# A two-layer decoder: three reorderings, in a state-space block and in latent attention

### Which function is being tuned?

```python
# state-space block, on layernorm(x)
x_in, z = split(x @ W_in)
xc = silu(causal_conv(x_in) @ pw_kernel + conv_bias)
x_dbl = xc @ W_x                                  # 16 + 8 + 8 low-rank columns
delta = softplus(x_dbl[..., :16] @ W_dt + b_dt)
Bm, C = x_dbl[..., 16:24], x_dbl[..., 24:]
h = exp(delta * A) * h + delta * Bm * xc          # a scan over the rows, for 8 states
y = (sum_n(C * h) + xc * D) * silu(z)
x = x + y @ W_out
...
# latent attention, on x after five blocks (16 heads of 8 columns)
scores = Q[..., :8] @ K.T / sqrt(8)
ao = softmax(scores) @ V
mla_out = concat(ao, zeros) @ o_w + o_b           # goes to the router and the experts
```

### What does the change do?

`cast_parts` becomes `cast_first`, issued ahead of softplus, and `cast_second`, issued within softplus behind its third chunk. VectorE makes the last state's read-out ahead of the next group's delta. In latent attention VectorE divides the heads of batch `t - 3` ahead of the first half of the maxima of batch `t`.

```diff
-            def cast_parts(g):
+            def cast_first(g):
 
                 for k in range(2):
                     reuse(act, row_done[k], use_of_row(g, k, N - 1) + 1) if not (isinstance(g, int) and g < 0) else None
                 act.wait_ge(row_read[0], use_of_low(g + 1) + 1)
                 act.activation(low_parts[:, :], low[0:3 * LOW, :], ACT.Copy).then_inc(parts_cast, 1)
+
+            def cast_second(g):
+
                 act.wait_ge(split, 2 * (g + 1) + 1)
                 act.activation(low_parts[0:2 * LOW, :], rest[:, :], ACT.Copy).then_inc(parts_cast, 1)
 
@@ -572,6 +575,8 @@
                     bank = front(g, DELTAS + m)
                     act.activation(above[:, m, :], bank[:, 0:T], ACT.Relu, bias=b_dt[:, m:m + 1])
                     act.activation(soft[:, m, :], bank[:, 0:T], ACT.Abs, bias=b_dt[:, m:m + 1]).then_inc(front_read[(DELTAS + m) % 2], 1)
+                    if m == 2:
+                        cast_second(g)
@@ -614,8 +619,8 @@
                     if n == 6:
+                        cast_first(g)
                         softplus(g)
-                        cast_parts(g)
@@ -629,8 +634,8 @@
             read_low(-1)
+            cast_first(-1)
             softplus(-1)
-            cast_parts(-1)
@@ -700,10 +705,9 @@
                     if n + 1 < N:
                         make_drive(g, n + 1)
-                    elif not final:
-                        make_delta(g + 1)
                     make_read_out(g, n)
                 if not final:
+                    make_delta(g + 1)
                     make_drive(g + 1, 0)
@@ -2096,11 +2100,10 @@
             def step(t, g, k, last_group):
                 par = k % 2
-                if has(t):
-                    find_max(t, 0)
                 if has(t - 3):
                     divide(t - 3, 1 - par)
                 if has(t):
+                    find_max(t, 0)
                     find_max(t, 1)
                     read_values(t, par)
```

### What does the profiler show before the change?

One profiled execution on the slowest core, in us unless ns is written; L12 is line 12 of the kernel. 1 busy time (PEld: TensorE's weight loads), 2 busy tenths in 40 slices (PEclk: granted clock), 3 DMA queues, 4 the chain that ended last, 5 costly groups with the idle time before them and its releaser, 6 DMA issues. The chain is left out here.

```text
span 3148.2 us, 60127 instructions
## 1 busy us (share of the span) xinstructions
PE 2729.9 (87%) x20702; PEld 1773.1 (56%) x20703; DVE 2000.7 (64%) x4542; ACT 1522.9 (48%) x2982; POOL 464.0 (15%) x482
## 2 busy tenths in 40 slices
PE   7788888996789999999876689999999887869994
PEld 3344444443456766677765357777776544456662
DVE  2588888888557777777554457777776444563334
ACT  2565656554146666666442146666665233202222
POOL 0000000000210000000033110100100122224441
PEclk9899999997989999999877789999999899969997
DMA  4000000000100000000000100000000300002125
GB/s 109 0 1 0 0 0 0 0 1 0 34 16 20 20 20 20 20 20 15 1 14 1 38 16 20 24 20 20 24 20 6 121 13 14 13 17 64 62 63 162
DMA packets 57937, 80.70 MB, mean 26 GB/s; under 512 B 8880, under 2 KB 47058, under 8 KB 57490
## 3 DMA queue, kind: packets, MB, share of 16 engines
q1 hardware_dynamic: 51778, 62.69, 6.9%
q0 software_dynamic: 6048, 16.52, 1.7%
HBM read 63.59 MB, written 15.60 MB: 25 GB/s over the span
## 5 line engine op out<-in xcount | busy, mean ns | idle before, releaser
L1116 DVE CUSTOM_DVE_ANT_0 xa_h_scores<-xa_h_score_bank,xa_h_added 112x375 f32<-112x375 f32 x1024 | 518.0, 544 | 148.5 <-PE xa_h_score_bank L1051 133.5
L1210 ACT ACTIVATE xa_h_probs<-xa_h_scores,xa_h_negmax 112x375 f32<-112x375 f32 x1024 | 561.4, 600 | 0.9 <-DVE xa_h_negmax L1123 0.6
L1063 PEld LDWEIGHTS xa_h_turn_bank<-keep_ident,xa_h_probs 112*125 112x125 f32 x3072 | 398.8, 190 | 91.2 <-DVE xa_h_probs_t L1130 22.2
L1063 PE MATMUL xa_h_turn_bank<-keep_ident,xa_h_probs 112*125 112x112 f32 x3072 | 438.6, 280 | 8.7 <-DVE xa_h_probs_t L1130 8.5
L1130 DVE COPY xa_h_probs_t<-xa_h_turn_bank 125x448 f32<-125x448 f32 x512 | 319.0, 623 | 150.8 <-PE xa_h_turn_bank L1063 137.5
L1216 ACT ACTIVATE xa_h_probs_t<-xa_h_turn_bank 125x448 f32<-125x448 f32 x256 | 138.6, 541 | 304.5 <-PE xa_h_turn_bank L1063 304.5
L464 PE MATMUL mb_y_bank<-mb_read_out,keep_ident 128*128 128x448 f32 x512 | 231.2, 600 | 25.6 <-DVE mb_read_out L666 25.6
L659 DVE TENSOR_TENSOR_SCAN mb_state<-mb_decay,mb_drive 128x1792 f32<-128x1792 f32 x64 | 248.6, 3884 | 2.1 <-ACT mb_decay L593 2.1
L1051 PE MATMUL xa_h_score_bank<-xa_h_keys,xa_h_queries 32*112 32x375 f32 x2048 | 231.8, 522 | 11.3 <-DVE xa_h_row_max L1116 10.7
L1076 PEld LDWEIGHTS xa_h_sums_bank<-xa_h_probs_t,xa_h_values 125*32 125x32 f32 x6144 | 142.0, 110 | 154.3 <-DVE xa_h_probs_t L1130 149.2
L1076 PE MATMUL xa_h_sums_bank<-xa_h_probs_t,xa_h_values 125*32 125x112 f32 x6144 | 202.7, 265 | 14.6 <-issue 7.0
(11 more groups left out here) (341 smaller groups left out, 4241.6 us busy)
## 6 DMA issues: line engine op xcount, KB each, us to landing
xa_context<-in_ctx_t SPq DMA_DIRECT2D x64, 375.0 KB, 3.1
lm_w<-in_m_w SPq DMA_DIRECT2D x16, 512.0 KB, 9.8
lm_e_wide<-lm_result_rows SPq DMA_DIRECT2D x8, 896.0 KB, 9.2
keep_x<-in_x SPq DMA_DIRECT2D x4, 896.0 KB, 15.4
lm_latent_rows<-lm_rows SPq DMA_DIRECT2D x8, 448.0 KB, 3.2
out_x<-keep_x SPq DMA_DIRECT2D x8, 448.0 KB, 5.9
xa_mask_raw<-in_key_mask SPq DMA_DIRECT2D x1, 1312.5 KB
mb_f_pw<-in_pw SPq DMA_DIRECT2D x1, 1024.0 KB
```

Source lines behind the costliest of these rows:

```text
L1063: last = pe.transpose(turn_bank[(par + kc) % 2][0:KP, g * S:(g + 1) * S], probs[par][:, g, kc * KP:(kc + 1) * KP], keep.ident[0:S, 0:S])
L1116: dve.tensor_tensor_reduce(scores[par][:, g, :], score_bank[g][0:S, 0:SK], added[s][:, :], 1.0, -BIG, ALU.add, ALU.max, row_max[par][:, g: ...
L1210: act.activation(probs[par][:, g, :], scores[par][:, g, :], ACT.Exp, bias=negmax[s][:, G * c + g:G * c + g + 1]).then_inc(probs_ready, 1)
```

### How fast was the old version?

| | |
|---|---|
| median of 3 runs | 3149.69 us (3149.64 to 3155.45) |
| the profiled execution, its span | 3149.95 us, 3148.2 us |
| granted TensorE clock, mean of the span | 0.922 |
| TensorE matmul busy | 2729.9 us (87%) |
| VectorE busy | 2000.7 us (64%) |
| ScalarE busy | 1522.9 us (48%) |
| GpSimd busy | 464.0 us (15%) |

### What did the forecast say?

The prediction took TensorE's waits to bound both stages: for the split at state-space group ends and for divided heads in latent attention. From 3149.7 us it took 41 and 39, giving 3070 us, range 3050 to 3092.

### Faster or slower?

The kernel now needs 2.6% less time.

The changed kernel takes 3071.3 us (median of 4 runs, 3070.51 to 3073.5) against 3152.57 us for the kernel before in the same session: a ratio of 0.9743, 95% interval 0.9726 to 0.9760. The medians differ by 81.3 us. The profiled executions have spans of 3148.2 us before and 3071.7 us after, 76.5 us less.

| stretch (us) | before | after | difference |
|---|---|---|---|
| start to the end of the state-space block | 820.24 | 785.75 | -34.5 |
| from there to the first maxima of latent attention | 1677.16 | 1677.33 | +0.2 |
| latent attention, first maxima to first row of the experts | 286.28 | 242.88 | -43.4 |
| experts, to the end | 364.5 | 365.7 | +1.2 |

The account below looks back on a forecast made before the run.

Parts of the forecast that it names:

- its two terms: State-space block, 41 us saved over six boundaries, first boundary and start; latent attention, 39 us saved over 29 steps.
- The main cause, latent attention: Latent attention: TensorE waits 43.9 us in all, almost all for divided heads, because division queues behind the maxima.
- The term: Latent attention: division first starts 1.41 us sooner; 1.35 us saved in each of 29 steps, 39 us.
- the maxima moved back would cost nothing: Latent attention: the maximum moved back still ends under the weighing and the next projection.
- The state-space block: At a group's end: TensorE stands 6.31 us for the split; with the cast ahead, spread and projection start about 6 us earlier.
- the 5.5 us forecast: State-space block: saving taken for each of six boundaries, with VectorE's work ending at about 371 to 372 instead of 377.17.
- GpSimd's disturbance of VectorE: State-space block: GpSimd will disturb some VectorE work of the seventh state; no separate size given.
- The start and the first boundary: State-space block: about 4 us saved at each; the first boundary has no projection.
- The cost that did not come: State-space block: both casts, 0.56 us each, lie inside softplus and push delta back by up to 1.1 us.
- The rival: Both stages: second releasers are as late, casts and GpSimd's disturbance add 2.5 us at eight boundaries, 3170 us; slower 0.02.

### Why was the prediction right in its sum and off in two terms?

The prediction was 3070 us, the measurement 3071.3. Both waits were the right ones, but that the sum came so close is partly luck, as its two terms missed in opposite directions: 41 us were forecast for the state-space block, the traces show 34.5; 39 us for latent attention, the traces show 43.4. The largest single cause of the gain is the division moved ahead in latent attention, 43.4 of the 76.5 us between the profiles; the casts moved ahead of and into softplus come second.

**The main cause, latent attention.** The step was that TensorE's weighing waits for the divided heads only because VectorE, in program order, takes a maximum of 1.09 us first. With the division ahead of the maxima and nothing else changed, the kernel took 3106.3 us instead of 3149.8, 43.5 us less, and the stage 242.8 us instead of 286.3. The term was mis-sized: it was 1.35 us for each of 29 steps, from the time by which VectorE could start the division sooner, while TensorE's own waits for the heads sum to 45.3 us in 30 waits, 1.51 us each, of which 1.7 us are left. TensorE's idle time in the stage fell by 40.6 us; the other 2.75 us are matmuls that run shorter, the granted clock over the stage being 0.98 instead of 0.96, which the sum did not have. In two other profiles the unchanged stage took 289.1 and 289.2 us instead of 286.3, all of it in longer matmuls, so this part is no larger than what the stage's matmuls vary between profiles. That the maxima moved back would cost nothing held: in the step shown the first half runs from 2590.65 to 2591.73 us, beside the weighing (2590.88 to 2591.85), and TensorE's next matmuls follow without a wait.

**The state-space block.** The step was that TensorE's spread, and the projection and last sum behind it, wait 6.31 us for a split that starts only behind softplus. With the casts ahead and inside softplus, and the read-out and the division left as they were, the kernel took 3121.9 us, and the block ended 30.9 us sooner. With the read-out alone moved it took 3149.1 us, no change: TensorE still waited 5.89 us for the split. On top of the casts, the read-out (and the division, which lies behind the block) brings 3.55 us net: 14.0 us off the seven boundaries, 6.0 of them at the first, where with the casts alone the last sum waited 6.29 us for the read-out; and 10.6 us given back, 5.8 between a group's first and third scans and 4.8 in the last group.

From the last scan of a group to the first of the next, 6.48 us were saved at the boundary shown, more than the 5.5 us forecast. The step that failed is the assumption that nothing is given back around it. Counted from a group's first scan to the first of the next, the six groups that end in a boundary with a projection saved 27.7 us, not 33: the first and the last of them took 5.7 and 6.6 us off, but the four between only 3.8 to 3.95, as 6.48 - 0.84 - 1.70 = 3.94 shows.

- 0.84 us is GpSimd's disturbance of VectorE ahead of the last scan, a read-out of 2.85 us instead of 2.02, which the prediction named and did not price.
- 1.70 us were not foreseen. TensorE, no longer held up, runs ahead into the next group's gates and stands there 2.57 us, because ScalarE may not overwrite the gates before VectorE has used the old ones. The granted clock then falls to 0.50 (1.2 GHz; 0.82 as the mean over 9.6 us), the eight matmuls behind the wait take 4.97 us instead of 3.27, which is the whole 1.70 us, and the third scan starts late. With the gating put ahead of the 0.75 us of statistics, the wait at the same boundary was 2.18 us, the clock 1.00, and the block ended 10.7 us sooner than with the change alone (the kernel took 3060.9 us, against 3071.3 in another session). Why the clock falls behind one stand and not behind another stays open: at the boundary into the first looped group TensorE stood 3.52 us in both kernels, with a clock of 1.00 in the changed kernel and of 0.82 with the gating moved.

The start and the first boundary, taken as 4 us each, gave 4.7 and 6.3. The last group, which the sum left out, took 92.3 us instead of 88.1, with TensorE at a granted clock of 0.82 instead of 0.93 from the last scan to the block's end. With the casts alone it took 87.6 us, so it does not come from them by themselves; no run isolates why the clock falls there.

**The cost that did not come.** Both casts inside softplus were to push delta back by up to 1.1 us. They did not: from the row copy of the last state to the end of the logarithm it was 11.33 us before and 11.13 us after. The second cast fits into a stretch where ScalarE had waited 0.73 us for TensorE's products. The rival, that every wait has a second releaser as late and the kernel ends at 3170 us, fell: the casts alone brought 27.9 us and the division alone 43.5. At one place its mechanism was right for each move by itself: the first boundary took 20.71 us before, 20.74 with the casts alone, where the last sum waited 6.29 us for the read-out, 19.97 with the read-out alone, where the spread waited 6.88 us for the split, and 14.75 with both.

### What carries over to other kernels?

Where an engine works in program order, look for short work that another engine waits for (a cast of 0.57 us, a division of 1.1 us) and which stands behind long work that nobody waits for yet; moving it ahead costs the same engine time and can take the whole wait away. Where two such pieces hold the same wait, moving either alone shows almost nothing (0.0 and 0.7 us at the first boundary here), and moving both shows the gain (6.0 us). Size the gain from the waiting engine's own waits, not from what the other engine does in between. An engine that is let go earlier meets its next wait sooner: read what releases that one, since behind a stand there TensorE's clock can fall and give part of the gain back (1.70 of 6.48 us here).

### What did the runs show of the hardware?

GpSimd and VectorE hold each other up, and either can be the one that pays. At the boundary shown of the changed kernel, GpSimd's second subtraction starts 0.02 us ahead of the last scan and takes 1.02 us; the scan takes 4.75 us instead of 3.88. At the first boundary the scan starts first, by 0.26 us (173.43 and 173.69): it keeps 3.88 us and the subtraction takes 4.44 us. In the run with the gating moved, at the boundary shown, the two start 0.02 us apart as in the first case, yet the scan keeps 3.88 us and the subtraction takes 4.72 us. In the kernel before, the first subtraction fell on delta's product and the second on the read-out:

```profile
361.12 2.40 POOL L380 TENSOR_TENSOR mb_rest<-mb_low,mb_low_parts 64x448 f32<-64x448 f32 x1 [83.92 <-ACT mb_low_parts L565]
...
362.67 2.73 DVE L646 TENSOR_TENSOR mb_delta_inner<-mb_delta,mb_inner 128x1792 f32<-128x1792 f32 x1
...
364.21 2.08 POOL L382 TENSOR_TENSOR mb_low_parts<-mb_rest,mb_low_parts 32x448 bf16<-32x448 f32 x1 [0.69 <-ACT mb_low_parts L567]
365.33 2.85 DVE L666 TENSOR_TENSOR mb_read_out<-mb_state,mb_rows 128x1792 f32<-128x1792 f32 x1
```

Both VectorE rows take 2.0 us elsewhere. So the split cost VectorE about 1.6 us at a boundary before (0.70 and 0.85), and costs it about 1.7 us after (0.83 on a read-out, 0.87 on the scan): it was moved, not removed. The Trainium skill, page "SBUF — State Buffer", section "Who interferes with whom", says that a VectorE instruction with two SBUF inputs contends with a GpSimd one that reads SBUF, and that whichever is second is blocked until the first is done. The traces agree on the size: the scan's 0.87 us more is nearly the 1.02 us of the subtraction, and the 4.72 us of the other run is the scan's 3.88 us plus about 0.8. They agree on the order where the scan starts 0.26 us first, and do not show it where the starts lie 0.02 us apart.

TensorE's clock fell behind some stands and not behind others. Behind the 2.57 us stand of the changed kernel it fell from 1.00 to 0.50 of full speed, that is from 2.4 to 1.2 GHz (0.50 from 360.0 to 361.9 us), and the eight matmuls took 4.97 us. Behind the 2.18 us stand with the gating moved it stayed at 1.00, and the same matmuls took 3.27 us. The length of the stand does not tell it by itself: behind two stands of 3.52 us each, one in either kernel, the clock once stayed at 1.00 and once fell (3.27 and 4.97 us). The Trainium skill, page "TensorE: Matmul & The Clock Gate", section "What's actually happening", says that a gate sets the array's clock by how busy the engine has recently been, with half of 2.4 GHz as the lower level. The rows agree on the lower level and on a fall behind idle time; what sets off the fall they do not settle.
